# One wait for the exponentials and one for the masks of a period's first value halves; masks and identity loaded behind x

**Profiler page.** One profiled execution on the slowest core, in us unless ns is written; L12 is line 12 of the kernel. 1 busy time (PEld: TensorE's weight loads), 2 busy tenths in 40 slices (PEclk: granted clock), 3 DMA queues, 4 the chain that ended last, 5 costly groups with the idle time before them and its releaser, 6 DMA issues.

```text
span 1304.8 us, 26451 instructions; the slowest of 8 cores (1295.9 to 1304.8 us)
## 1 busy us (share of the span) xinstructions
PE 1248.8 (96%) x9968; PEld 676.3 (52%) x9968; DVE 446.8 (34%) x807; ACT 706.6 (54%) x792; POOL 182.8 (14%) x258
## 2 busy tenths in 40 slices
PE   4989999999999999999988999999999999999997
PEld 2645756656657566565444544444444444444443
DVE  1444243343443334424242575212221222132123
ACT  0058878888788898888998755111112211301123
POOL 2002112122021111211323010210011011101100
PEclk9999999999999999999998999999999999999999
DMA  9922323323233232223673023850245134504512
GB/s 151 165 38 50 58 51 59 59 58 59 42 66 58 50 66 43 50 47 61 138 178 99 10 74 121 284 158 19 81 148 157 67 108 150 163 31 132 159 49 112
DMA packets 39447, 119.83 MB, mean 92 GB/s; under 512 B 13344, under 2 KB 13344, under 8 KB 37152
## 3 DMA queue, kind: packets, MB, share of 16 engines
q0 software_dynamic: 24672, 100.68, 32.7%
q1 hardware_dynamic: 14656, 17.47, 4.2%
HBM read 145.13 MB, written 27.39 MB: 132 GB/s over the span
## 4 chain that ended last, share of the span: by engine, by line
PE 87%; ACT 5%; DMA 3%; issue 2%; DVE 2%; POOL 0%; DVEq 0%; ACTq 0%; POOLq 0%
PE pp L354 20%; PE ops L678 16%; PE dps L1130 13%; PE gps L1076 13%; PE ups L1070 13%; PE sps L628 9%; ACT pt L636 5%; DMA xb<-xP 3%; PE dps L975 3%; PE pp L312 1%; PE tps L1001 0%; PE pp L273 0%; DVE pt L656 0%; PE pp L291 0%; DVE sq L418 0%
## 5 line engine op out<-in xcount | busy, mean ns | idle before, releaser
L636 ACT ACTIVATE pt<-sps,cbias 128x1024 bf16<-128x1024 f32 x544 | 571.5, 1118 | 92.8 <-PE sps L628 87.0
L678 PE MATMUL ops<-pt,vbuf 64*65 64x512 bf16 (+3 forms) x2560 | 331.0, 346 | 7.3 <-DVE pt L656 4.1
L1082 ACT ACTIVATE sgb<-gps 128x512 bf16<-128x512 f32 x96 | 57.3, 597 | 369.5 <-PE gps L1076 369.5
L628 PE MATMUL sps<-qbuf,kbuf 64*128 64x512 bf16 (+3 forms) x1280 | 220.6, 347 | 12.3 <-ACT pt L636 11.2
L678 PEld LDWEIGHTS ops<-pt,vbuf 64*65 64x65 bf16 x2560 | 153.3, 108 | 91.0 <-issue 26.3
L354 PE MATMUL pp<-xb,wkq 64*128 64x512 bf16 x1344 | 187.5, 379 | 4.1 <-DVE kbuf L370 2.5
L1070 PE MATMUL ups<-x1T,wgu 128*128 128x512 bf16 x768 | 181.4, 379 | 0.0
L1076 PE MATMUL gps<-x1T,wgu 128*128 128x512 bf16 x768 | 181.4, 379 | 0.0
L1130 PE MATMUL dps<-wd,hbuf 128*128 128x512 bf16 x768 | 166.4, 379 | 0.0
L1085 DVE SCALAR_TENSOR_TENSOR hbuf<-ups,sgb 128x512 bf16<-128x512 f32 x96 | 66.4, 692 | 260.7 <-ACT sgb L1082 260.7
L720 POOL TENSOR_TENSOR ofm<-ostg,lb 64x512 bf16<-64x512 f32 x64 | 82.2, 1284 | 365.0 <-DMA lb<-linvd 362.6
(11 more groups left out here) (71 smaller groups left out, 604.9 us busy)
## 6 DMA issues: line engine op xcount, KB each, us to landing
wgu<-wgub POOLq DMA_DIRECT2D x96, 512.0 KB, 3.8
wgub<-wguP POOLq DMA_DIRECT2D x24, 512.0 KB, 5.8
xb<-xP POOLq DMA_DIRECT2D x8, 1024.0 KB, 36.8
lb<-linvd SPq DMA_DIRECT2D x32, 256.0 KB, 3.6
x<-xtok POOLq DMA_DIRECT2D x16, 512.0 KB, 5.8
yout<-x SPq DMA_DIRECT2D x15, 512.0 KB, 2.6
wdb<-wdP POOLq DMA_DIRECT2D x12, 512.0 KB, 5.8
wd<-wdb POOLq DMA_DIRECT2D x6, 1024.0 KB, 6.6
```

What stands on the lines that cost most here:

```text
L628: mm = pe.matmul(buf[:, h * 512 + so:h * 512 + so + w], kt[r, kb * 128:kb * 128 + 128], qt[r, g * 512 + q0:g * 512 + q0 + w], start=True, ...
L636: exp_at[j] = s_act.inc(act.activation(pt[j % NPT][:, :], buf[:, :], AF.Exp, bias=cbias[p % 2][:, 0:1]))
L678: mm = pe.matmul(ops[:, h * 512 + q0:h * 512 + q0 + w], vt[r, c0:c0 + 65], pt[j % NPT][r, h * 512 + so:h * 512 + so + w], start=(s["first" ...
L1082: gps_free[0] = s_act.inc(act.activation(sgb[j][:, :], gps[:, :], AF.Silu, scale=QS))
```

**Timings so far.**

| | us |
|---|---|
| three timed runs: median (lowest, highest) | 1448.77 (1306.36, 1481.3) |
| profiled execution | 1305.8 |
| its span on the slowest core (eight cores: 1295.9 to 1304.8) | 1304.8 |
| TensorE busy | 1248.8 (96%) |
| ScalarE busy | 706.6 (54%) |
| VectorE busy | 446.8 (34%) |
| GpSimd busy | 182.8 (14%) |

**Reference program.**

```python
x = _layernorm(x + _L0_attn_ref(x, Wq, Wk, Wv, Wo))      # x: (4, 4096, 1024) f32, 16 heads of 64, causal
x = _layernorm(x + _L0_ffn_ref(x, w_gate, w_up, w_down)) # hidden 3072, int weights times 1/127
# attention: softmax(0.125 * Q K^T, causal) V, then Wo
# ffn: (silu(x Wg^T) * (x Wu^T)) Wd^T
```

**Change tried.** Three loads of constants (masks, identity, `self4`) are issued by the sync engine after the last slice of x has landed, and no longer as its first commands. `spread` waits for their semaphore at 48, that is for all three. The wait for a step's probabilities ahead of each first value half goes; `firsts` waits once for each of the two semaphores, at the highest count that any of its steps has, before its matmuls. `firsts` is called for two steps and then for the rest of a period, or for the whole of the first period of a bank.

```diff
-        s_ini.inc(sp_q.dma_start(mk[:, :], maskd), 16)
-        s_ini.inc(sp_q.dma_start(ident[:, :], identd), 16)
-        s_ini.inc(sp_q.dma_start(self4[:, :], selfd), 16)
         dve.memset(onesb[:, :], 1.0)
...
         load_wv(1)
+
+        wait(sp_q, s_xb[NTS - 1], 16)
+        s_ini.inc(sp_q.dma_start(self4[:, :], selfd), 16)
+        s_ini.inc(sp_q.dma_start(mk[:, :], maskd), 16)
+        s_ini.inc(sp_q.dma_start(ident[:, :], identd), 16)
...
         def spread(p):
-            wait(dve, s_ini, s_ini.n)
+            wait(dve, s_ini, 48)
...
             if half_turn == 0:
-                wait(pe, pt_at[j][0], pt_at[j][1])
                 if s["first"]:
...
             def firsts(steps):
+
+                for sem in (s_act, s_dve):
+                    got = [pt_at[j][1] for j in steps if pt_at[j][0] is sem]
+                    if got:
+                        wait(pe, sem, max(got))
                 for j in steps:
                     values(j, 0, heads)
```

**Predicted.** It took TensorE to bound the attention stage and x the loading. From 1306.4 us, the lowest time before, it took about 2 us (attention 0 to 1, loads 1 to 1.6) to reach 1304 us, range 1298 to 1309.

**After the run.** About level: a run takes 0.19% more time than it did.

The change makes the kernel a little slower. The median was 1308.89 us with the change and 1305.61 us before it. The ratio is 1.0019 with a 95% interval of 1.0010 to 1.0028, or 2.5 us; the means of the runs lie 2.9 us apart.

A forecast was written before the change was run, and what follows sets the result against it.

The forecast's parts named there:

- the attention: Attention stage, bound by TensorE: merging the waits for exponentials and masks was put at 0 to 1 us gained.
- the loads: Start, bound by x: three constant loads moved behind x let each slice land up to 1.6 us sooner; gain 1 to 1.6 us.
- The waits that are met: Attention, between value matmuls: a wait already met costs nothing the trace shows; six matmuls take 0.64 us back to back.
- The step that failed: Attention: exponentials and masks are computed a period ahead, so waiting once for the later should rarely hold anything up.
- The threat to the other side: 32 score banks: first half stands 0.4 us longer for the second mask, adding 13 us, to about 1318 us.

**Why the prediction was wrong.**

The prediction gave the attention 0 to 1 us and the loads 1 to 1.6 us, both won, and forecast 1304 us, 2 us below before. The kernel became 2.5 us slower. The main cause is the merged waits: alone, with the loads left where they were, they cost 3.6 us (ratio 1.0028, 1.0016 to 1.0039). Below, a unit is one bank of one pass, numbered from 0, and its evacuation is VectorE's copy of its results into one of two staging buffers.

- The loads. Priced at 1 to 1.6 us from the 1.6 us that the three constants occupy the transfer engines; moved alone they won 1.1 us, plus or minus 0.7 (ratio 0.9991). This step was right in sign and, within that error, in size; the traces show the first exponential only 0.4 us earlier. They were thought to be there 6.5 us in time; in one trace VectorE stood 0.61 us for the last of them, so there the margin is used up.
- The waits that are met. That they cost nothing was right: a full period's six value matmuls take 0.65 us with one wait fewer and 0.64 with it, and the mean length of the 21- and 29-step banks is the same to 0.1 us.
- The step that failed is the sentence that exponentials and masks are made a period ahead, so that one wait for the later one should rarely hold anything up, which put the attention at 0 to 1 us gained. In each pass's 13-step bank the last two periods have two steps, all masked. In the first such bank a reduction of 0.69 us for the next pass's norms stood on VectorE ahead of the mask of the period's second step. A wait per step let the first step's pair of value matmuls run while that mask was made; the merged wait took that away, and the bank went from 16.36 to 16.58 us on every core. Over the seven such banks ahead of the last pass, the two merged waits alone add 1.3 us in the mean of the eight cores' traces. TensorE's waits for masks rose from 3.3 to 4.3 us in the mean of the cores. The six waits of 4.1 us read from the trace before showed what a wait per step still costs, not what it hides. With the reload of x left out, both merged waits cost 1.7 us (plus or minus 1.5), which is of that size.
- What the prediction left out is the end of the attention. It took the stages as separate, and priced nothing behind the waits. Late in the attention the small transfers that carry a bank's sums meet the burst that reloads x; on the slowest core after the change a 4 KB transfer took 11.5 us, the three of one unit 22.6 us in sum, TensorE stood 8.1 us for the staging buffer and came back at a granted clock of 0.50. That stand, ahead of the evacuation of unit 29, was there before too, at 0.8 to 4.3 us; the mean time from the evacuation of unit 28 to that of unit 29 went from 15.1 to 17.9 us. With the reload left out that time is 13.1 us with and without merged waits, and the cost of the merged waits falls from 2.7 to 1.5 us in the mean of the cores, that of merging only the exponentials' waits from 2.1 to 0.6. So about half of the cost of both merged waits, and most of that of the exponentials', shows only where the reload is; the drops of 1.2 and 1.6 us are each known to about 1 us. Which cores are hit can be read from the traces. GpSimd issues the loads of x right behind the scaling of unit 26; where that scaling ended at most 4.2 us before the evacuation of unit 27, the time between the evacuations of units 28 and 29 was 15.0 to 22.1 us, and elsewhere 13.7 to 14.8 us (26 and 22 cores, of six kernels).
- The threat to the other side was named, a longer stand for the second mask, at 13 us for 32 banks. The mechanism was right; it bites in one kind of bank of four, the 13-step banks, at 0.2 us in the first of them and not 0.4.

Open is why merging the exponentials' waits makes the meeting with the reload worse. In the traces it lengthens the attention up to unit 27 by 0.6 us, most of it in the 13-step bank of the sixth pass, which took 17.2 and 16.9 us in two kernels with it and 16.4 to 16.5 us in four with a wait per step; what it waits for there was not followed. Open too is why merging the masks' waits alone cost the slowest core nothing measurable (1.0001, 0.9992 to 1.0011) although it lengthens the 13-step banks and the mean of the cores' spans rose by 0.7 us (plus or minus 0.5). A free staging buffer for the bank whose evacuation stood removed that stand, but left the changed kernel 4.1 us slower than the kernel before with the same buffer (plus or minus 2.2), so it is not that one buffer that carries the loss; the profiled executions of those kernels do not show where it went. The whole change was not run with the reload left out.

**What to carry to other kernels.**

Here a wait that was already met cost nothing that can be seen (0.64 us for six matmuls with it, 0.65 without), so taking such waits out won nothing; joining two that are not always met takes away the work that ran between them. Before joining, look on the engine that releases them for what else stands ahead in its order, in the shortest banks first. And where a small transfer sits on the path beside a burst, as here with 11.5 us for 4 KB, a shift of a microsecond upstream can come back larger: price the place where it arrives.

**What the runs showed that was not expected.**

- A 4 KB transfer beside the reload took 11.5 us, and a median of 9.0 us in that stretch on one core, against 1.9 to 3.2 us on all cores of the kernels without the reload. The Trainium skill, "DMA: Bandwidth & Descriptors", section "Queues, rings and completion order", says that each transfer engine takes turns between its queues, packet by packet; no run here shows the turns, and the 11.5 us say only that a small transfer got no quick passage.
- One stand of 8.1 us left the clock granted at 0.50 for about 10 us in all, from 690 to 700 us of that core's trace; in the part behind the stand, near 5 us, six value matmuls took 1.49 us, against 0.83 us at the full clock.
